# Reordering the first two items of each attention across four engines

## The chip, the cores and the metric

One Trainium2 chip, eight cores, one program on all of them. Each core holds four of the 32 sequences and does the whole network for them; the cores exchange nothing. The metric is the device time of the slowest core in microseconds (us), over repeated executions. TensorE is the matmul engine (PE in the profile, PEld its weight loads), VectorE is DVE, ScalarE is ACT, GpSimd is POOL, and SyncE (SP) issues the DMAs.

## What is computed

Four residual blocks on `x` (32 x 128 tokens x 128), each behind a layer norm:

```python
x = x + xattn(layernorm(x), ctx, L0 weights)      # 16 heads of 64, 77 context rows of 96
x = x + moe(layernorm(x), L0 weights)             # 16 routed experts, 4 of them per token
x = x + xattn(layernorm(x), ctx, L1 weights)
x = x + ffn(layernorm(x), L1 weights)             # self-attention and 8 gated experts
# xattn: q = x@Wq; k = ctx@Wk; v = ctx@Wv
#        out = softmax(q k^T / 8) v @ Wo + bo
```

The change lies in the two `xattn` blocks, called attention 0 and attention 1 here.

## The kernel before, in words

Wq and Wk are multiplied together per head, and the product with the context gives "keys" for each pair of heads: eight pairs p = 0 to 7, each of two PSUM banks. A keys pair is two 32-bit parts: ScalarE copies the rounded high part out of PSUM (`keys`, L1116), and VectorE subtracts it from PSUM for the low part (`keys_lo`, L1536; counted in `kp_lo`). `KEYS_AT` says which banks a pair uses. "Values" are context times Wv, one bank for each of eight items; ScalarE copies them out (L1121).

An attention works through eight items (a batch of 128 tokens with one half of the heads: items 0 and 1 use keys 0 to 3, items 2 and 3 keys 4 to 7, and so on again for the second pair of batches). An item j passes through these steps:

- TensorE `scores` (L80 to L82) into two banks, then VectorE `maxima` (L1476) and `below_maxima` (L1483, counted in `sub`), which subtracts and writes to SBUF;
- ScalarE `exps` (L1125), then VectorE `sums` (L1489) and the reciprocal (L1491);
- GpSimd `normed` (L1921) in two halves of four heads;
- TensorE `weights_T` (L540) transposes them, half by half, into banks 4 and 5; ScalarE copies each half to `pT` (L1131, counted in `t_sb`);
- TensorE `attended` (L560) multiplies with the values; the result in bank 6 is copied to `oT` (L1496 on VectorE, L1136 on ScalarE: `attended_on_act` says where).

Each engine runs an order written out by hand: `slot(L, k, ...)` for k = 0, 1, ... does what belongs to items k, k-1 and k-2, with extra work put in by `x0_fill`, `x1_fill`, `x0_before`, `x0_after`, `x1_before`, `x1_after`. An engine never passes an instruction that waits. In attention 0 before the change:

- ScalarE: keys 4 and 5, exponential 0, the high part of the second half of Wv (`split_raw`, L1097), keys 6 and 7, exponential 1, values 0 and 1; then `pT` 0, values 2, values 3, exponential 2; then `pT` 1, values 4, exponential 3, values 5; then `pT` 2, values 6, exponential 4.
- VectorE: item 0's maxima and subtraction, keys-low 4 and 5, item 1's maxima and subtraction, sums 0, keys-low 6 and 7, sums 1, item 2's maxima and subtraction, the layer-norm statistics of the second pair of batches (`moments(0, 1)`, L1448 and L1451), the copy of attended item 0, the normalising of that pair (L1456), sums 2 and so on.
- TensorE: scores 0, keys 4 and 5, scores 1, keys 6 and 7, values 0 and 1, four filler matmuls (`keep_clock`, L430), `weights_T(0)`, scores 2, values 2, `attended(0)`, values 3, `weights_T(1)`, scores 3, two token transposes, values 4, `attended(1)`, values 5, `weights_T(2)`, scores 4, values 6.
- GpSimd: the two low parts of Wv (L1914), the output bias added to x (L1908), `normed(0)`, `normed(1)`, the second pair's reciprocal standard deviation (L1898 and L1900), `normed(2)`. SyncE loads the next Wv and Wo when both low parts are done.

`weights_T(0)` writes banks 4 and 5, in which keys 7 stand, so it waits for all eight low parts:

```python
if j == 0:
    pe.wait_ge(K["kp_lo"], (NCH, 2 * NCH)[L])      # NCH = 8
```

In attention 1 the keys are nearly all done by then. There ScalarE copies both halves of `pT` 0 and then takes exponential 1; VectorE normalises the second pair of batches (`normalise(2, 1)`) right behind item 1's subtraction, ahead of sums 1; and GpSimd does `normed(0)`, a low part of an expert weight (`w_lo(0)`, L1914), `normed(1)`.

Of the kernel before, what the change touches and what calls it, by code (L numbers as in the profile page):

```python
# [37 lines left out]
HI8 = H // 2  # L38
KEYS_AT = (2, 0, 4, 2, 4, 6, 0, 4)
WQ_BANK = ((0, 7), (0, 1))  # L40
# [55 lines left out]
def attended_on_act(L, j):  # L96

    return L == 1 and j != ITEMS - 2

# [70 lines left out]
def network(nc, a, out):  # L170
    with ExitStack() as ctx:
# [246 lines left out]
        def _(pe):  # L418
# [108 lines left out]
            def weights_T(L, j):  # L527

                S = X[L]
                for odd in range(2):  # L530
                    pe.wait_ge(S["norm"], 2 * j + odd + 1)
                    need(pe, S["t_sb"], 2 * j - 1 + odd)
                    if j == 0:

                        pe.wait_ge(K["kp_lo"], (NCH, 2 * NCH)[L])
                    if odd:

                        need(pe, *bank5_filled(L, j + 1))
                    for m in range(HALF):
                        last = T.transpose(bank(4 + odd, NK, P, m * P), prob[:, j % 3, HALF * odd + m], ident[:])  # L540
                    last.then_inc(S["t_psum"], 1)
# [117 lines left out]
            def x0_fill(k, ahead):  # L659
# [19 lines left out]
                if k == 1:  # L679

                    pe.wait_ge(X[0]["sub"], 1)
                    keys(0, 6, KEYS_AT[6])
                    pe.wait_ge(K["kp_lo"], 5)
                    keys(0, 7, KEYS_AT[7])
                    pe.wait_ge(K["kp_lo"], 6)
                    for n in range(2):
                        values(0, n, values_bank(0, n))
                    pe.wait_ge(X[0]["sub"], 2)
                    keep_clock(4, 3)
                if k in WT_BEHIND:  # L690
# [399 lines left out]
        def _(act):  # L1090
# [8 lines left out]
            def halves(t, piece, rows):  # L1099
                return t[0:rows, piece * BANK:(piece + 1) * BANK]  # L1100
# [25 lines left out]

            def weights_T(L, j):
                for odd in range(2):
                    act.wait_ge(X[L]["t_psum"], 2 * j + odd + 1)
# [8 lines left out]
            def slot(L, k, before_exp, after_exp):  # L1138
                if 2 <= k < ITEMS + 2 and (L, k) != (1, 2):
                    weights_T(L, k - 2)  # L1140
                before_exp(k)
                if (L, k) == (1, 1):
                    weights_T(1, 0)
                if 2 <= k < ITEMS + 2 and attended_on_act(L, k - 2):
                    attended(L, k - 2)
                if k < ITEMS:
                    exps(L, k)
                after_exp(k)

# [4 lines left out]
            def x0_before(k):  # L1154
                if k == 0:
                    for p in (4, 5):
                        keys(0, p, KEYS_AT[p])
                if k == 1:
                    for p in (6, 7):
                        keys(0, p, KEYS_AT[p])  # L1160
                if k == 3:
                    tokens_hi(0, 1)
                if (k, True) in VALUES[0]:
                    values(0, VALUES[0][k, True], 5)
                if k == 2:

                    values(0, VALUES[0][k, False], 7)

                if k in (5, 6):
# [5 lines left out]
            def x0_after(k):  # L1175
                if k == 0:
                    split_raw(2, 0, 1, halves(wv_h, 1, CD))
                if k == 1:
                    for n in range(2):
                        values(0, n, values_bank(0, n))  # L1180
                if k > 2 and (k, False) in VALUES[0]:
# [255 lines left out]
        def _(dve):  # L1437
# [65 lines left out]
            def slot(L, k, fill):  # L1503
                if (L, k) == (0, 1):
                    maxima(L, k)
                    below_maxima(L, k)
                if 1 <= k <= ITEMS:
# [4 lines left out]
                if (L, k) == (1, 1):  # L1512
                    keys_lo(1, 7, KEYS1_BANK[7])
                if k < ITEMS and (L, k) != (0, 1):
                    maxima(L, k)
                    below_maxima(L, k)
# [26 lines left out]
            def x0_fill(k, ahead):  # L1543
                if ahead:
                    if k == 2:
                        moments(0, 1, (LD["x"], 16))
                    if k == 3:
# [6 lines left out]
                if k == 0:  # L1554
                    for p in (4, 5):
                        keys_lo(0, p, KEYS_AT[p])
                if k == 2:
                    normalise(0, 1)
# [224 lines left out]
            def x1_fill(k, ahead):  # L1783
                if ahead:
# [6 lines left out]
                    return  # L1791
                if k == 1:
                    normalise(2, 1)
                if k == 2:
# [96 lines left out]
        def _(pool):  # L1891
            G = nc.gpsimd

            def rstds(st, pr):
# [5 lines left out]
                G.tensor_tensor(rstd[:, bs], var_eps[:, bs], minus_half[:], ALU.pow).then_inc(LN["rstd"], 1)  # L1900

            def bias_added(L, pr):

# [29 lines left out]
            low_part(2, 0, 0, wv_h, wv_l, CD, 0)  # L1933
            low_part(2, 0, 1, wv_h, wv_l, CD, 0)
            bias_added(0, 0)
            for k in range(1, ITEMS + 1):
                normed(0, k - 1)
                if k == 2:
                    rstds(0, 1)
                if k == 3:  # L1940
                    bias_added(0, 1)
# [29 lines left out]
            for k in range(1, ITEMS + 1):  # L1971
                if k == 7:
                    rstds(3, 0)
                normed(1, k - 1)
                if k == 7:
                    pool.wait_ge(LN["xn"], 3 * NB + PAIR)
# [64 lines left out]
```

## Time and profile before

| | us |
|---|---|
| time, median of 3 runs (205.32 to 205.64) | 205.44 |
| the profiled execution | 205.14 |
| its span (slowest core, first to last instruction) | 203.4 |
| spans of the eight cores | 201.7 to 203.4 |
| PE busy in the span | 191.6 (94%) |
| DVE, ACT, POOL busy | 155.2, 130.3, 72.8 |
| PE's share of the chain that ended last | 68% |
| DVE's, ACT's and POOL's share of it | 15%, 7%, 2% |

All rows are of core 5, the slowest. Attention 0 takes from about 18 to 65 us of the span, attention 1 from about 100 to 142 us. In a row of the chain the first number is when a piece of the chain began and the second how long the chain ran through it. In a row of a timeline they are the start of the first instruction of the group and its busy time. An instruction's pipeline overlaps the next one's by about 0.1 us, so the next often starts before the one ahead has ended. The bracket at the end is the idle time of the engine before it, with what ended it.

### The profile page before, as it was taken

The numbers are of one execution on the slowest core, as the hardware profiler recorded it, in microseconds if no ns is written. First come the engines' busy times: TensorE is split into PE (matmuls) and PEld (weight loads), VectorE is DVE, ScalarE is ACT, GpSimd is POOL, SyncE is SP. The second block draws the span as 40 slices with busy tenths as digits, with TensorE's granted clock in tenths as the row PEclk, the third lists the DMA queues.
The fourth block names the chain that finished last, engine by engine and source line by source line (L and its number), as shares of the span: only waits on it lengthen the run. The fifth ranks groups of instructions, "written<-read, shape, count | busy, mean of one in ns | idle before, by whom it ended". The sixth has DMA issues, their size and how long they took to land.

```text
span 203.4 us, 3871 instructions; the slowest of 8 cores (201.7 to 203.4 us)
## 1 busy us (share of the span) xinstructions
PE 191.6 (94%) x1376; PEld 157.3 (77%) x1376; DVE 155.2 (76%) x329; ACT 130.3 (64%) x252; POOL 72.8 (36%) x93
## 2 busy tenths in 40 slices
PE   7788989999999998999998999999999999999994
PEld 2477867789989895666875889888998979887773
DVE  0277978787784899886789786774587888999984
ACT  2266947565570679683667886566399789866630
POOL 0012545255240103643406968585200006432220
PEclk9999999999999999999999999999999999999999
DMA  5999741000033000000042203303403008100001
GB/s 85 244 255 210 187 141 49 2 0 5 0 103 106 0 3 0 0 0 2 16 92 83 91 24 94 101 7 103 106 0 104 5 4 231 79 0 2 0 0 52
DMA packets 16565, 13.15 MB, mean 65 GB/s; under 512 B 3625, under 2 KB 14451, under 8 KB 16419
## 3 DMA queue, kind: packets, MB, share of 16 engines
q1 hardware_dynamic: 16547, 12.91, 24.4%
q8 instruction: 11, 0.18, 0.4%
q14 instruction: 7, 0.06, 0.1%
HBM read 12.63 MB, written 0.28 MB: 63 GB/s over the span
## 4 chain that ended last, share of the span: by engine, by line
PE 68%; DVE 15%; ACT 7%; DMA 3%; issue 3%; POOL 2%; SPq 1%; DVEq 0%
PE banks L80 13%; PE banks L81 11%; PE banks L82 11%; PE banks L590 7%; PE banks L560 7%; PE banks L540 6%; DMA ctx_raw<-in_ctx 3%; DVE kp_l L1536 2%; PE banks L484 2%; DVE x_prob L1483 2%; PE banks L651 1%; DVE x_mx L1476 1%; ACT x_pT L1131 1%; DVE f_w_l L1702 1%; PE banks L471 1%
## 5 line engine op out<-in xcount | busy, mean ns | idle before, releaser
L1921 POOL TENSOR_TENSOR x_prob<-x_prob,x_ri 128x308 f32<-128x308 f32 x32 | 21.7, 699 | 26.4 <-DVE x_ri L1491 26.3
L1342 ACT ACTIVATE f_h<-banks,f_cols 128x256 f32<-128x256 f32 (+1 forms) x48 | 24.5, 547 | 6.7 <-PE banks L82 5.9
L1781 DVE TENSOR_TENSOR f_hl<-f_h,f_hh 128x512 fp32r<-128x512 f32 x32 | 22.8, 722 | 3.1 <-ACT f_hh L1349 1.7
L2003 POOL TENSOR_TENSOR f_acc<-f_acc,f_part 128x256 f32<-128x256 f32 (+1 forms) x10 | 11.4, 1141 | 35.2 <-ACT f_acc L1395 19.4
L1131 ACT COPY x_pT<-banks 77x512 f32<-77x512 f32 x32 | 17.1, 582 | 8.0 <-PE banks L540 7.8
L80 PE MATMUL banks<-f_hh,f_w_h 128*128 128x256 f32 (+1 forms) x58 | 20.7, 356 | 1.1 <-POOL f_hl L1952 0.5
L80 PE MATMUL banks<-xh,f_w_h 128*128 128x256 f32 (+1 forms) x58 | 20.4, 352 | 0.6 <-ACT f_h L1208 0.4
L81 PE MATMUL banks<-xl,f_w_h 128*128 128x256 f32 (+1 forms) x58 | 19.3, 334 | 0.0
L81 PE MATMUL banks<-f_hl,f_w_h 128*128 128x256 f32 (+1 forms) x58 | 19.3, 332 | 0.0
L82 PE MATMUL banks<-f_hh,f_w_l 128*128 128x256 f32 (+1 forms) x58 | 19.2, 331 | 0.0
L82 PE MATMUL banks<-xh,f_w_l 128*128 128x256 f32 (+1 forms) x58 | 19.2, 331 | 0.0
L540 PE MATMUL banks<-ident,x_prob 128*77 128x128 f32 x128 | 17.5, 276 | 1.6 <-POOL x_prob L1921 1.4
L560 PE MATMUL banks<-x_pT,v 77*64 77x128 f32 x256 | 17.5, 279 | 0.5 <-ACT x_pT L1131 0.5
L540 PEld LDWEIGHTS banks<-ident,x_prob 128*77 128x77 f32 x128 | 14.5, 147 | 4.1 <-POOL x_prob L1921 3.6
L560 PEld LDWEIGHTS banks<-x_pT,v 77*64 77x64 f32 x256 | 13.6, 136 | 4.1 <-issue 2.1
L590 PE MATMUL banks<-wo,x_oT 128*128 128x128 f32 x128 | 16.5, 280 | 0.0
L1476 DVE TENSOR_REDUCE x_mx<-banks 128x8 f32<-128x616 f32 x16 | 12.5, 784 | 4.5 <-PE banks L82 4.5
L590 PEld LDWEIGHTS banks<-wo,x_oT 128*128 128x128 f32 x128 | 15.1, 192 | 1.0 <-issue 1.0
L80 PEld LDWEIGHTS banks<-f_hh,f_w_h 128*128 128x128 f32 x58 | 10.9, 188 | 6.3 <-issue 2.0
L1489 DVE TENSOR_REDUCE x_rs<-x_prob 128x8 f32<-128x616 f32 x16 | 12.5, 783 | 2.8 <-ACT x_prob L1125 2.7
L1125 ACT ACTIVATE x_prob<-x_prob 128x616 f32<-128x616 f32 x16 | 11.5, 718 | 4.6 <-DVE x_prob L1483 4.5
L1116 ACT CAST kp_h<-banks 128x616 fp32r<-128x616 f32 x16 | 10.8, 677 | 5.0 <-PE banks L82 4.9
(234 smaller groups left out, 491.7 us busy)
## 6 DMA issues: line engine op xcount, KB each, us to landing
raw<-in_L_ffn_W SPq DMA_DIRECT2D x8, 512.0 KB, 4.4
wo<-in_L_xattn_Wo SPq DMA_DIRECT2D x2, 512.0 KB, 7.8
f_gb<-gates_by_expert SPq DMA_DIRECT2D x2, 512.0 KB, 5.6
f_gb<-gates_by_expert SPq DMA_DIRECT2D x1, 1024.0 KB, 8.7
raw<-in_L_xattn_Wv SPq DMA_DIRECT2D x2, 384.0 KB, 6.4
raw<-in_L_xattn_Wq SPq DMA_DIRECT2D x2, 256.0 KB, 5.9
f_h<-in_L_ffn_up_w SPq DMA_DIRECT2D x1, 512.0 KB, 8.5
f_h<-in_L_ffn_down_w SPq DMA_DIRECT2D x1, 512.0 KB, 5.8
```

The source lines that it names most:

```text
L80: pe.matmul(out, a_hi, b_hi, start=first, stop=False)
L81: pe.matmul(out, a_hi, b_lo, start=False, stop=False)
L82: return pe.matmul(out, a_lo, b_hi, start=False, stop=last)
L540: last = T.transpose(bank(4 + odd, NK, P, m * P), prob[:, j % 3, HALF * odd + m], ident[:])
L560: last = T.matmul(ps[DH * odd:DH * (odd + 1), at:at + P], v[:, b, h * DH:(h + 1) * DH], pT[:, j % 2, HALF * odd + m], start=True, stop=True)
L590: last = T.matmul(bank(WO_BANK[b], P, P), oT[:, c, b % PAIR], wo[L][:, c * P:(c + 1) * P], start=c == 0, stop=c == NCH - 1)
L1131: S_.copy(pT[:, j % 2, HALF * odd:HALF * (odd + 1)].rearrange("k m t -> k (m t)"), bank(4 + odd, NK, BANK)).then_inc(X[L]["t_sb"], 1)
L1342: last = S_.activation(h1[:, s % RING1, hs], bank(s % 2, P, hs.stop - hs.start, hs.start), ACT.Relu, bias=cols[:, c:c + 1])
L1476: x_steps[L].link(V.tensor_reduce(mx[:, j % 2].rearrange("p (o m) -> p o m", o=2), sim_ps(j), AX_X, ALU.max))
L1489: x_steps[L].link(V.tensor_reduce(rs[:, j % 2], prob[:, j % 3], AX_X, ALU.add))
L1781: V.tensor_tensor(hl1[:, b], h1[:, b], hh1[:, b].bitcast(F32), ALU.subtract).then_inc(M["h_lo"], 1)
L1921: G.tensor_tensor(prob[:, j % 3, hs], prob[:, j % 3, hs], ri[:, j % 2, hs].unsqueeze(2).broadcast_to([P, HALF, NK]), ALU.mult).then_inc(X[ ...
```

## The change

- VectorE, attention 0: item 1's maxima and subtraction move behind sums 0 and keys-low 6 and 7; the second pair's statistics move ahead of sums 1; the copies of attended items 0 and 1 leave.
- ScalarE, attention 0: exponential 0 goes ahead of keys 5; keys 6 goes ahead of the second Wv high part; values 0 and 1 and `pT` 0 go ahead of exponential 1; attended item 0 is copied between values 2 and values 3, and attended item 1 ahead of exponential 3.
- TensorE, attention 0: keys 6 and 7 change banks (`KEYS_AT`), so that `weights_T(0)` waits for seven low parts, and keys 6 waits for keys-low 4. The four filler matmuls go.
- GpSimd, attention 0: the second low part of Wv and the bias go behind `normed(0)`, and the second pair's standard deviation ahead of `normed(1)`.
- Attention 1: ScalarE takes exponential 1 between the two halves of `pT` 0; GpSimd instead of VectorE normalises the second pair, between `normed(0)` and `w_lo(0)`.

```diff
-KEYS_AT = (2, 0, 4, 2, 4, 6, 0, 4)
+KEYS_AT = (2, 0, 4, 2, 4, 6, 4, 0)
 def attended_on_act(L, j):
-    return L == 1 and j != ITEMS - 2
+    return j < 2 if L == 0 else j != ITEMS - 2
...
# TensorE
-                        pe.wait_ge(K["kp_lo"], (NCH, 2 * NCH)[L])
+                        pe.wait_ge(K["kp_lo"], (NCH - 1, 2 * NCH)[L])
                 if k == 1:
+                    pe.wait_ge(K["kp_lo"], 5)
+                    keys(0, 6, KEYS_AT[6])
                     pe.wait_ge(X[0]["sub"], 1)
-                    keys(0, 6, KEYS_AT[6])
-                    pe.wait_ge(K["kp_lo"], 5)
                     keys(0, 7, KEYS_AT[7])
...
-                    pe.wait_ge(X[0]["sub"], 2)
-                    keep_clock(4, 3)
# ScalarE
-                if 2 <= k < ITEMS + 2 and (L, k) != (1, 2):
+                if 2 <= k < ITEMS + 2 and k != 2:
                     weights_T(L, k - 2)
                 before_exp(k)
+                if (L, k) == (0, 1):
+                    weights_T(0, 0)
                 if (L, k) == (1, 1):
-                    weights_T(1, 0)
+                    weights_T(1, 0, (0,))
                 if 2 <= k < ITEMS + 2 and attended_on_act(L, k - 2):
                     attended(L, k - 2)
+                if (L, k) == (0, 2):
+                    values(0, VALUES[0][2, False], 7)
                 if k < ITEMS:
                     exps(L, k)
+                if (L, k) == (1, 1):
+                    weights_T(1, 0, (1,))
                 after_exp(k)
             def x0_before(k):
                 if k == 0:
-                    for p in (4, 5):
-                        keys(0, p, KEYS_AT[p])
+                    keys(0, 4, KEYS_AT[4])
                 if k == 1:
-                    for p in (6, 7):
-                        keys(0, p, KEYS_AT[p])
+                    keys(0, 6, KEYS_AT[6])
+                    split_raw(2, 0, 1, halves(wv_h, 1, CD))
+                    keys(0, 7, KEYS_AT[7])
+                    for n in range(2):
+                        values(0, n, values_bank(0, n))
...
-                if k == 2:
-                    values(0, VALUES[0][k, False], 7)
             def x0_after(k):
                 if k == 0:
-                    split_raw(2, 0, 1, halves(wv_h, 1, CD))
-                if k == 1:
-                    for n in range(2):
-                        values(0, n, values_bank(0, n))
+                    keys(0, 5, KEYS_AT[5])
# VectorE
-                if (L, k) == (0, 1):
-                    maxima(L, k)
-                    below_maxima(L, k)
                 if 1 <= k <= ITEMS:
                     sums(L, k - 1)
...
-                if k < ITEMS and (L, k) != (0, 1):
+                if k < ITEMS:
                     maxima(L, k)
                     below_maxima(L, k)
             def x0_fill(k, ahead):
                 if ahead:
-                    if k == 2:
-                        moments(0, 1, (LD["x"], 16))
...
+                if k == 1:
+                    moments(0, 1, (LD["x"], 16))
             def x1_fill(k, ahead):
...
-                if k == 1:
-                    normalise(2, 1)
# GpSimd
+            def normalise(st, pr):
+                pool.wait_ge(LN["rstd"], NPAIR * st + pr + 1)
+                for b in range(PAIR * pr, PAIR * (pr + 1)):
+                    G.tensor_scalar(xn[:, b], xb(b), mv[:, b, 0:1], rstd[:, b:b + 1], ALU.subtract, ALU.mult).then_inc(LN["xn"], 1)
             rstds(0, 0)
             low_part(2, 0, 0, wv_h, wv_l, CD, 0)
-            low_part(2, 0, 1, wv_h, wv_l, CD, 0)
-            bias_added(0, 0)
             for k in range(1, ITEMS + 1):
-                normed(0, k - 1)
                 if k == 2:
                     rstds(0, 1)
+                normed(0, k - 1)
+                if k == 1:
+                    low_part(2, 0, 1, wv_h, wv_l, CD, 0)
+                    bias_added(0, 0)
...
                 normed(1, k - 1)
+                if k == 1:
+                    normalise(2, 1)
```

## Rows read from the trace of the kernel before

**Rows 1.** The chain that ended last, attention 0: start, length, engine and line.
```profile
21.08 0.71 DVE kp_l L1536
...
24.13 0.71 DVE x_rs L1489
...
24.87 0.21 DVE x_ri L1491
...
25.15 1.36 POOL x_prob L1921 x2
...
31.20 0.58 ACT v L1121
31.79 0.62 ACT x_prob L1125
32.40 0.97 ACT x_pT L1131 x2
...
33.41 0.46 PE banks L80
```

**Rows 2.** Timeline of TensorE: the first fillers, and around the first transposes.
```profile
1.46 3.59 PE L425 MATMUL banks<-xT 128*128 128x512 bf16 x8 [1.46 <-DVE xT L1862]
...
24.79 1.09 PE L430 MATMUL banks<-wv_h,cT_h 96*128 96x512 f32 x4
26.58 1.07 PE L540 MATMUL banks<-ident,x_prob 128*77 128x128 f32 x8 [0.70 <-POOL x_prob L1921]
```

**Rows 3.** Timeline of VectorE, attention 0.
```profile
24.99 1.45 DVE L1536 TENSOR_TENSOR kp_l<-banks,kp_h 128x616 fp32r<-128x616 f32 x2
...
29.38 0.80 DVE L1483 TENSOR_TENSOR x_prob<-banks,x_mx 128x616 f32<-128x616 f32 x1
30.09 0.48 DVE L1448 BATCH_NORM_STATS2 bn<-x 128x6 f32<-128x128 f32 x2
30.61 0.25 DVE L1451 BATCH_NORM_AGGREGATE mv<-bn 128x2 f32<-128x6 f32 x2
```

**Rows 4.** Timeline of ScalarE, attention 0.
```profile
21.08 0.68 ACT L1116 CAST kp_h<-banks 128x616 fp32r<-128x616 f32 x1 [0.17 <-PE banks L82]
...
35.02 0.72 ACT L1125 ACTIVATE x_prob<-x_prob 128x616 f32<-128x616 f32 x1
...
36.80 1.07 ACT L1131 COPY x_pT<-banks 77x512 f32<-77x512 f32 x2
```

**Rows 5.** Timeline of GpSimd, attention 0.
```profile
22.96 1.30 POOL L1914 TENSOR_TENSOR wv_l<-raw,wv_h 96x512 fp32r<-96x512 f32 x1 [2.35 <-ACT wv_h L1097]
24.22 0.74 POOL L1908 TENSOR_TENSOR x<-x,bo 128x256 f32<-128x256 f32 x1
...
31.20 0.70 POOL L1900 TENSOR_TENSOR rstd<-var_eps,minus_half 128x2 f32<-128x2 f32 x1
```

**Rows 6.** The chain that ended last, attention 1.
```profile
107.33 1.33 PE banks L540 x8
...
109.27 0.63 ACT x_prob L1125
...
109.92 0.81 DVE x_rs L1489
```

**Rows 7.** Timeline of VectorE, attention 1.
```profile
107.91 0.80 DVE L1483 TENSOR_TENSOR x_prob<-banks,x_mx 128x616 f32<-128x616 f32 x1
108.62 0.90 DVE L1456 TENSOR_SCALAR xn<-x,mv,rstd 128x128 f32<-128x128 f32 x2
```

**Rows 8.** Timeline of GpSimd, attention 1.
```profile
107.90 1.28 POOL L1914 TENSOR_TENSOR f_w_l<-raw,f_w_h 128x512 fp32r<-128x512 f32 x1
```

**Rows 9.** Stretches: from and to, length, busy time by engine, granted clock, DMA.
```profile
24.80:31.00 6.20, 5.50 (x41) 3.97 (x40) 4.89 (x13) 2.70 (x6) 2.94 (x6) 1.00 0.58 143
...
45.00:62.00 17.00, 17.00 (x171) 15.33 (x171) 13.28 (x28) 9.50 (x18) 6.17 (x9) 1.00 0.12 37
```

**Rows 10.** DMA issues: size of one, median us from issue to landing.
```profile
raw<-in_L_xattn_Wv SPq DMA_DIRECT2D x2, 384.0 KB, 6.4
```

More of the change, by code:

```diff
@@ L1125, in exps, with weights_T @@
                 S_.activation(prob[:, j % 3], prob[:, j % 3], ACT.Exp, scale=DH ** -0.5).then_inc(X[L]["exp"], 1)
-            def weights_T(L, j):
-                for odd in range(2):
+            def weights_T(L, j, odds=(0, 1)):
+                for odd in odds:
                     act.wait_ge(X[L]["t_psum"], 2 * j + odd + 1)
```

## The prediction

> **What bounds the kernel now.** I read the table first, then the chain of waits inside each attention, then each engine's timeline there, engine against engine. Over the span the bound is TensorE (94% busy, 68% of the chain), but not in the first items of an attention. Between 20 and 34 us the chain runs through VectorE, GpSimd and ScalarE and touches TensorE only where it has been waiting [rows 1]. TensorE stood idle 0.70 us before the first transposes, behind four filler matmuls that took another 1.09 [rows 2]; exponential 2 waited on ScalarE for values 3, whose copy held the chain from 31.20 to 31.79 [rows 1] although item 2's subtraction was done at 29.38 + 0.80 = 30.18 [rows 3]; and values 4 waited until 33.41 for the second `pT` copies [rows 1]. Later, from 45 to 62 us, TensorE is busy 17.00 of 17.00 us [rows 9]: nothing waits there, so a gain made ahead of it shifts the rest, and so would a loss. Attention 1 has the same pattern: first transposes at 107.33, `pT` 0, exponential 1 from 109.27 on the chain, sums 1 at 109.92 [rows 6].
>
> **Attention 0, worked forward from 21.08,** where item 0's subtraction and keys-low 4's start meet; up to there nothing changes. Semaphores between engines cost 0.02 to 0.07 us (reciprocal's end 25.08 to `normed` 25.15 [rows 1]). I take the lengths in which one VectorE instruction follows the next: a keys-low 0.71, a reduction 0.82 with its link, a reciprocal 0.12 to the next start (0.21 to its end), a subtraction 0.80 to its end [rows 1, 3, 6].
>
> - *Exponential 0 ahead of keys 5.* The exponential now runs at 21.1, so keys 5's high part moves from 21.08 to 21.1 + 0.62 = 21.7 and ends, with its 0.68, at 22.4 [rows 1, 4]. Keys-low 4 ends at 21.8 as before; VectorE then idles 0.65 us until keys-low 5 at 22.44.
> - *Sums 0 next.* Sums 0 at 23.16, reciprocal 23.98 to 24.2. `normed(0)` runs 24.26 to 25.6 against 25.15 to 26.5 [rows 1]: 0.9 us earlier, as item 1's maxima and subtraction (1.5) left its path and the idle 0.65 came in.
> - *Bank swap.* Keys-low 6 ends at 24.9. `weights_T(0)` needs that one, the first half of `normed(0)` (24.26 + 0.68 = 24.94) and an engine that ends values 1 at about 25.0. It starts at 25.05 against 26.58 [rows 2], and its second half at 25.7. Before it also needed keys-low 7, which ended at 24.99 + 1.45 = 26.44 [rows 3]. The fillers' 1.09 us lay inside that wait, so their removal by itself is worth nothing. Keys 6's new wait for keys-low 4 costs TensorE some 0.2 us, with scores 1 ahead and values 0 behind it, and that is given back before 25.0. Keys 7's wait for item 0's subtraction is long met.
> - *What pays for it: item 1.* Its maxima and subtraction come behind keys-low 7: 22.44 + 0.72 + 0.94 + 0.72 + 0.71 + 0.82 + 0.80 = 27.15, where it was 24.13 [rows 1]. So exponential 1 starts at 27.2, 3.0 us late, and ends at 27.9. `pT` 0 stands ahead of it on ScalarE and is done at 26.95, so it doesn't hold it up. The statistics (0.48 + 0.25 and their link, 0.77 [rows 3]) fill VectorE's wait for exponential 1, 27.07 to 27.84, so they cost nothing; without that cover they would cost 0.77.
> - *Item 2.* Sums 1 at 27.9, reciprocal to 28.95, maxima 2 at 28.9, subtraction 2 from 29.65 to 30.45: 0.27 later than before. Yet exponential 2 starts with it at 30.5, as attended item 0 (about 29.0) and values 3 (29.9 to 30.4) have been copied by then. Before it ended at 31.79 + 0.62 = 32.41 [rows 1]; now at 31.2. That is 1.2 us.
> - *GpSimd.* Behind `normed(0)` stand the low part of Wv (1.30), the bias (0.74), and the standard deviation (0.70, with a shorter addition ahead of it), done at 28.9 against `normed(1)`'s start at 29.0 [rows 5]. The low part ends at 26.9 and values 2 wants it at 27.0; both fit with 0.1 us to spare. `weights_T(1)` then waits 0.1 and 0.25 us for the halves of `normed(1)`.
> - *Queue of SyncE.* The next Wv and Wo are issued behind that low part, at 27 instead of 24.3 [rows 5]. Wv lands in about 6.4 us [rows 10], at 34, and is first used two slots behind the `pT` copies of 36.80 [rows 4]: at least 3 us of cover.
> - *Items 1 and 2 on.* `pT` 1 moves with exponential 2, so values 4 starts at 32.2 instead of 33.41 (1.2 us). `attended(1)` is done at 34.15; its copy now stands on ScalarE ahead of exponential 3, which so starts at 34.65 against 35.02 [rows 4], a gain of only 0.4. Behind it come values 5 (35.3) and `pT` 2 at 35.75 against 36.80: 1.05 us. Values 6 waits for that, and from it on TensorE runs on without a gap. I take **1.0 us** for attention 0.
>
> The bounds of this part: if every hand-over costs what the cheapest row shows, the 1.2 us of values 4 is kept (1.2); if the three places with 0.1 us of slack each slip by a semaphore or two, and ScalarE's copy of attended item 1 pushes further, some 0.4 is lost (0.6).
>
> **Attention 1.** Item 1's subtraction ends at 107.91 + 0.80 = 108.71 [rows 7], but exponential 1 waited behind the second `pT` half, which came only when `weights_T(0)` was done at 108.66 [rows 6]. Taken between the halves it starts at 108.74 instead of 109.2 and ends 0.43 us earlier. VectorE is free, since `normalise(2, 1)` (0.90 [rows 7]) has left; it would otherwise have ended at 109.52, just when sums 1 now starts (109.49). So the move to GpSimd is worth 0.03 there, and sums 1 comes 0.43 earlier than 109.92. The second `pT` half ends at 109.95 instead of 109.27. `attended(0)` waits for it, but it waited before for the token transposes behind the normalising, until 109.95 too, so this is free.
>
> No row shows a two-scalar operation on GpSimd. By width, the 308 columns of a `normed` half (0.68) give 0.28 for each 128 columns, 0.6 for two; from above, the 0.70 of the power row, which has two columns, for each: 1.4 [rows 1, 5]. I take 0.8, nearer the plain arithmetic. `normed(0)` ends at 107.9 where `w_lo(0)` started [rows 8], so the tokens are ready between 108.5 and 109.3, and TensorE comes to them at 109.2. `w_lo(0)` (1.28) then ends by 110.6 at the latest, where `normed(1)` now wants to start. Nothing is lost up to 1.4 us. The gain is **0.4 us**, with bounds of 0 (the price above 1.8) and 0.45.
>
> **Sum.** 1.0 + 0.4 = 1.4 us. The profiled execution has 205.14 us, 1.7 of it outside its span; it becomes 203.7, and its span 202.0. It lies 0.3 under the median, so from 205.44 I forecast **204.0 us**, by the bounds of both parts 203.8 to 204.85.
>
> **Rivals.** No change that can be told is within 0.2%, or 0.4 us, here.
>
> 1. *Both gains, 204.0.* Range 203.6 to 204.5. For it: the working starts from hand-overs that the rows show, and behind it TensorE has no gap to swallow the shift [rows 9].
> 2. *One gain only partly, 204.5 to 205.0.* Item 1 now comes 3.0 us late and every piece between keys-low 5 and exponential 2 follows the last with at most 0.1 us of slack. Half a microsecond more there, on VectorE or GpSimd, leaves 0.5 + 0.4 in all, 204.55; attention 1's gain alone would be 205.0.
> 3. *The change doesn't do what it says: no change, 205.4.* Either the later item 1 eats what the earlier item 0 wins (1 us more on the path between 22.4 and 30.5, for instance if keys 5 came later still) and the GpSimd normalising takes over 1.8 us; each has to happen.
> 4. *Slower, by the clock.* The fillers go, and transposes, waits and short products follow. If TensorE fell from 2.4 to 1.2 GHz, matmuls would take about twice as long: the first eight fillers, behind an idle engine, took 3.59 us, 0.45 each, and four later ones 1.09, 0.27 each [rows 2]. The stretch from 24.8 to 31 holds 5.50 us of matmuls [rows 9]; all of it at the low rate would add some 5, so 204.0 + 5 = 209. It decides from 1.4 us of such work (no change), and from 1.9 us on the kernel is measurably slower. Against it: that stretch had 0.70 us idle and a granted clock of 1.00, which is 2.4 GHz [rows 9], and by my working it now has four or five waits of 0.1 to 0.3 us, together about 1.0.
>
> The Trainium skill has a rule that speaks for the fourth ("TensorE: Matmul & The Clock Gate", Part 4: PE-mode transpose): transposes don't count as activity for the full clock in the way products do. The trace doesn't bear it out as a danger here: from 45 to 62 us the transposes run among the products at 1.00 [rows 9]. By the rule alone the time would be the fourth's 209.
>
> **How the numbers follow.** Chances: first 0.63, second 0.17, third 0.09, fourth 0.07, more gain than forecast, under 203.6, 0.04. Faster by over 0.2% is 0.63 + 0.17 + 0.04 = 0.84, within 0.2% 0.09, slower 0.07. The range that holds eight in ten takes the first and second: 203.5 to 205.0.
>
> **What would show it.** In the profile after: first transposes at about 25.05; item 1's subtraction ended at about 27.15; exponential 2 from 30.5; values 4 at 32.2; `pT` 2 at 35.75; the 45 to 62 us pattern 1.0 us earlier with no gap; in attention 1 everything 1.0 earlier, and from sums 1 on 1.4. GpSimd's two normalising instructions should take under 1.4 us together, and the granted clock should stay at 1.00. The prediction is wrong if `normed(1)` or exponential 2 start later than 29.5 and 31.0, if values 4 or 6 wait for something other than `pT`, or if the clock falls.

## The result and the profile after

The kernel after takes 203.95 us (median of 10 runs, 203.13 to 221.61) beside 206.29 for the kernel before (10 runs, 205.32 to 209.12). A run in which a die shows a clearly lower clock than the other, as the one of 221.61 does with 0.82 to 0.92, is left out of the ratios here and below. The ratio is 0.9895, 95% interval 0.9866 to 0.9925: 1.05% faster, where 0.7% was forecast. The slowest core of the profiled run is core 1, span 202.1 us.

A core's head, up to the first `scores`, varies by some 2 us from core to core and run to run (16.6 to 18.9 us in these two profiles). So all stages below are counted from the start of scores 0 on the same core. That is 18.26 on the core shown of before (core 5) and 18.88 on the one shown of after (core 1): 0.62 is taken off an after time to put it on the clock of the prediction. From scores 0 to the span's end all eight cores of before take 185.0 to 185.15 us, and all eight of after 183.2 to 183.3: **1.8 us less**, where 1.4 was forecast.

The chain of waits of after in attention 0 (start, length, engine, what) answers to [rows 1]:

```profile
30.43 1.30 PE banks L540 x8
...
32.83 0.46 PE banks L80
...
34.83 0.59 ACT x_oT L1134
35.41 0.34 ACT x_prob L1123
...
36.39 1.08 ACT x_pT L1129 x2
37.47 0.04 issue
37.52 0.46 PE banks L80
```

Up to 32.8 it has left VectorE, GpSimd and ScalarE for TensorE. Only between 34.83 and 37.52 does it still run through ScalarE. The timelines behind it: TensorE's first transposes, which no longer show an idle time ahead [rows 2]; VectorE's item 1 and 2 subtractions [rows 3]; exponentials 1 to 3 and `pT` 1 and 2 on ScalarE [rows 4]; GpSimd [rows 5].

```profile
25.64 1.31 PE L540 MATMUL banks<-ident,x_prob 128*77 128x128 f32 x8
...
30.41 1.32 PE L540 MATMUL banks<-ident,x_prob 128*77 128x128 f32 x8
...
32.41 0.38 PE L444 MATMUL banks<-ident,xn 128*128 128x128 f32 x2
32.83 0.46 PE L80 MATMUL banks<-wv_h,cT_h 96*77 96x512 f32 x1
```

```profile
23.06 0.80 DVE L1532 TENSOR_TENSOR kp_l<-banks,kp_h 128x616 fp32r<-128x616 f32 x1 [0.65 <-ACT kp_h L1114]
...
26.96 0.80 DVE L1482 TENSOR_TENSOR x_prob<-banks,x_mx 128x616 f32<-128x616 f32 x1
27.68 0.48 DVE L1447 BATCH_NORM_STATS2 bn<-x 128x6 f32<-128x128 f32 x2
...
28.54 0.80 DVE L1488 TENSOR_REDUCE x_rs<-x_prob 128x8 f32<-128x616 f32 x1
...
30.28 0.80 DVE L1482 TENSOR_TENSOR x_prob<-banks,x_mx 128x616 f32<-128x616 f32 x1
```

```profile
27.79 0.72 ACT L1123 ACTIVATE x_prob<-x_prob 128x616 f32<-128x616 f32 x1 [0.23 <-DVE x_prob L1482]
...
31.11 0.72 ACT L1123 ACTIVATE x_prob<-x_prob 128x616 f32<-128x616 f32 x1
31.74 1.05 ACT L1129 COPY x_pT<-banks 77x512 f32<-77x512 f32 x2
...
35.31 0.72 ACT L1123 ACTIVATE x_prob<-x_prob 128x616 f32<-128x616 f32 x1
...
36.39 1.07 ACT L1129 COPY x_pT<-banks 77x512 f32<-77x512 f32 x2
```

```profile
28.79 0.71 POOL L1894 TENSOR_TENSOR rstd<-var_eps,minus_half 128x2 f32<-128x2 f32 x1
29.66 1.36 POOL L1921 TENSOR_TENSOR x_prob<-x_prob,x_ri 128x308 f32<-128x308 f32 x2 [0.16 <-DVE x_ri L1490]
```

Stretches (from and to, length, then busy time and count of PE, PEld, DVE, ACT and POOL, granted clock, DMA share, GB/s): scores 0 to values 6, first of before, then of after with the later stretch that answers to [rows 9].

```profile
18.26:37.92 19.66, 18.65 (x134) 15.24 (x135) 16.71 (x33) 13.19 (x24) 9.73 (x14) 1.00 0.45 121
```

```profile
18.88:37.52 18.64, 18.50 (x131) 14.44 (x131) 15.68 (x32) 14.54 (x26) 9.24 (x13) 1.00 0.57 145
45.00:61.60 16.60, 16.60 (x168) 14.92 (x168) 12.99 (x27) 9.49 (x18) 6.16 (x9) 1.00 0.14 42
```

TensorE idled 19.66 - 18.65 = 1.01 us in this stretch and idles 0.14 now. The stretch is 1.02 shorter: 0.87 of idle time has gone and 0.15 of busy time. The fillers' 1.09 are gone, but most of it is taken up again by pieces that take longer now: the first transposes, which begin before their second half is ready, take 1.31 instead of 1.07, the second 1.32 instead of 1.04, and from scores 0 to the end of values 1, with the new wait of keys 6, it is 25.64 - 18.88 = 6.76 instead of 24.79 - 18.26 = 6.53. The clock stays at 1.00, and from 45 us on TensorE is busy throughout, as before.

Attention 1, by the chain [rows 6] and by GpSimd's timeline [rows 8]:

```profile
107.51 0.81 DVE x_prob L1482
108.32 0.02 issue
108.35 0.73 ACT x_prob L1123
109.08 0.03 issue
109.10 0.80 DVE x_rs L1488
```

```profile
107.53 1.57 POOL L1900 TENSOR_SCALAR xn<-x,mv,rstd 128x128 f32<-128x128 f32 x2
109.07 1.27 POOL L1914 TENSOR_TENSOR f_w_l<-raw,f_w_h 128x512 fp32r<-128x512 f32 x1
110.31 1.35 POOL L1921 TENSOR_TENSOR x_prob<-x_prob,x_ri 128x308 f32<-128x308 f32 x2
```

Exponential 1 starts 0.03 behind its subtraction. The two normalising instructions take 1.57 us on GpSimd.

The two attentions give 1.02 and 0.43. The remaining 0.35 is in the last block, 45 us behind attention 1's first items: the residual of hidden chunk 6 (`f1_lo(6)`, VectorE, `f_hl`). Its high part comes from ScalarE, as the `f_hh` lines show (core 0 of before, then core 0 of after):

```profile
157.58 0.62 ACT L1349 CAST f_hh<-f_h 128x512 fp32r<-128x512 f32 x1
```

```profile
158.66 0.69 DVE L1781 TENSOR_TENSOR f_hl<-f_h,f_hh 128x512 fp32r<-128x512 f32 x1 [0.78 <-PE banks L82]
```

```profile
157.13 0.62 ACT L1348 CAST f_hh<-f_h 128x512 fp32r<-128x512 f32 x1
```

```profile
157.86 0.69 DVE L1777 TENSOR_TENSOR f_hl<-f_h,f_hh 128x512 fp32r<-128x512 f32 x1 [0.43 <-ACT f_hh L1348]
```

Before it starts 158.66 - 158.20 = 0.46 behind its operand, after 157.86 - 157.75 = 0.11. So it is on all eight cores of both; the expectations below call this difference 0.34. Neither the edits nor the prediction touch this block.

### The profile page after: what moved, and what is told of

It is laid out like the page before. It is cut to its first block, busy times and chain, and to the rows that moved or that the text cites. A ratio compares the mean times of both kernels' runs of the same rounds, so it can differ in the third digit from the quotient of the medians.

```text
span 202.1 us, 3863 instructions; the slowest of 8 cores (200.8 to 202.1 us)
## 1 busy us (share of the span) xinstructions
PE 191.8 (95%) x1372; PEld 156.5 (77%) x1372; DVE 153.2 (76%) x325; ACT 131.7 (65%) x254; POOL 74.2 (37%) x95
## 4 chain that ended last, share of the span: by engine, by line
PE 71%; DVE 12%; ACT 7%; DMA 3%; issue 2%; POOL 1%; SPq 1%; DVEq 0%
PE banks L80 15%; PE banks L81 12%; PE banks L82 12%; PE banks L590 7%; PE banks L560 7%; PE banks L540 6%; DMA ctx_raw<-in_ctx 3%; PE banks L484 2%; DVE kp_l L1532 1%; PE banks L651 1%; ACT x_prob L1123 1%; DVE x_prob L1482 1%; DVE f_w_l L1698 1%; DVE x_mx L1475 1%; ACT kp_h L1114 1%
## 5 line engine op out<-in xcount | busy, mean ns | idle before, releaser
L540 PE MATMUL banks<-ident,x_prob 128*77 128x128 f32 x128 | 18.0, 277 | 0.5 <-POOL x_prob L1921 0.5
L1532 DVE TENSOR_TENSOR kp_l<-banks,kp_h 128x616 fp32r<-128x616 f32 x16 | 12.6, 789 | 2.4 <-ACT kp_h L1114 2.3
```

The source lines that it names most:

```text
L1532: V.tensor_tensor(pair_sb(kp_l, p), pair_ps(b), pair_sb(kp_h, p).bitcast(F32), ALU.subtract).then_inc(K["kp_lo"], 1)
```

## The experiments

Eleven kernels. Us from the start of scores 0, median of the cores, to the first transposes (T 0), to attention 0's first Wo product (Wo), to attended item 1 of attention 1 (att. 1), to the residual above, its lateness behind its operand, and to the span's end; then the timed ratio to before with its 95% interval.

| kernel | T 0 | Wo | att. 1 | residual | late | end | ratio |
|---|---|---|---|---|---|---|---|
| before | 8.32 | 25.76 | 95.95 | 141.70 | 0.46 | 185.1 | 1 |
| after | 6.76 | 24.73 | 94.49 | 139.89 | 0.11 | 183.25 | 0.9895 (0.9866 to 0.9925) |
| att0_alone | 6.76 | 24.73 | 94.91 | 140.32 | 0.11 | 183.65 | 0.9937 (0.9912 to 0.9963) |
| att1_alone | 8.33 | 25.77 | 95.52 | 140.95 | 0.11 | 184.3 | 0.9961 (0.9934 to 0.9987) |
| before_pad4 | 8.33 | 25.78 | 95.96 | 141.34 | 0.10 | 184.6 | 0.9969 (0.9947 to 0.9992) |
| after_pad4 | 6.77 | 24.73 | 94.49 | 140.23 | 0.47 | 183.5 | 0.9910 (0.9877 to 0.9943) |
| before_no_filler | 8.32 | 25.76 or 27.24 | 95.94 or 97.4 | 141.7 or 143.17 | 0.46 | 185.1 or 186.55 | 1.0045 (1.0018 to 1.0072) |
| after_no_swap | 7.43 | 25.04 | 94.81 | 140.23 | 0.11 | 183.55 | 0.9898 (0.9854 to 0.9941) |
| copy1_on_vector | 6.76 | 24.55 | 94.28 | 139.71 | 0.11 | 183.05 | 0.9872 (0.9830 to 0.9915) |
| norm_on_vector | 6.76 | 24.73 | 94.48 | 139.89 | 0.10 | 183.25 | 0.9912 (0.9882 to 0.9943) |
| item1_first | 8.28 | 26.10 | 95.85 | 141.27 | 0.11 | 184.6 | 0.9984 (0.9950 to 1.0019) |
| item1_first_filler | 8.28 | 26.11 | 95.86 | 141.26 | 0.10 | 184.6 | 0.9965 (0.9935 to 0.9996) |
| scores2_early | 6.76 | 24.55 | 94.74 | 140.25 | 0.11 | 183.65 | 0.9926 (0.9885 to 0.9968) |

The ratios' intervals are some 0.6% wide; between kernels that differ by a few tenths of a us the columns decide, as they agree within 0.1 us from core to core, the ends within 0.15. Ends of cores whose granted clock dips near the end of the span are left out (cores 4 to 7 of the last three kernels, 6 and 7 of att1_alone, 4 and 5 of before_pad4).

**One attention alone, and where the third part comes from.** The kernel after, with attention 1 undone:

```diff
-                    weights_T(1, 0, (0,))
+                    weights_T(1, 0)
                     ...
-                    weights_T(1, 0, (1,))
 # and normalise(2, 1) from GpSimd back to VectorE
```

> The kernel after with attention 1 as it was before (second pT half ahead of exponential 1, the normalising of the second token pair on VectorE). My theory: attention 0 is worth 1.0 us by itself, attention 1 0.4, and a further 0.4 comes from one late residual in the last block, which was 0.34 us behind its operand before and is on time after; that residual is VectorE's instruction 316 before (semaphore instructions counted), 312 after, 314 here. If its lateness goes with the place in VectorE's program, it is on time here too, and the span is 1.4 us shorter than before. Rival: the late residual goes with the time at which attention 1 ends; then it is late here, and the span is 1.0 shorter. Second rival: the parts are not separate, and attention 0 by itself gives under 0.8.

The kernel before with those lines the other way round:

> The kernel before with attention 1's edits alone (exponential 1 between the two halves of pT 0, the normalising of the second token pair on GpSimd). My theory: 0.4 us in attention 1, seen as exponential 1 starting 0.4 to 0.5 earlier and values and scores behind attended 1 0.4 earlier; the late residual of the last block is instruction 314 on VectorE here; if its lateness goes with the place, it is on time and the span is 0.8 shorter than before; if not, 0.4 shorter. Rival: attention 1's gain needs attention 0's and is under 0.2 by itself.

Attention 0 alone brings Wo from 25.76 to 24.73, all of its 1.0; attention 1 alone brings attended 1 from 95.95 to 95.52, its 0.43. The parts are separate. In both the residual is on time, and both ends gain about 0.4 more than their attention (1.45 and 0.8). So it does not go with the time at which attention 1 ends.

**Four instructions that do nothing.** To before, and to after, with a tile of four columns for them:

```diff
+        pad = sb("pad", [P, 4])
 ...
             V.memset(zeros, 0.0).then_inc(C["warm"], 1)
+            for i in range(4):
+                V.memset(pad[:, i:i + 1], 0.0)
```

> The kernel before with four one-column memsets more on VectorE in its first idle microseconds; nothing needs them. Theory of the place in the program: the residual that was late as VectorE's instruction 316 is now 320 and on time, the lateness falls on one four places earlier, where 0.4 us of idle time follows and hides it, and the span is 0.3 to 0.4 us shorter than before. Rival (timing of operands, of a product or of a transfer): nothing changes, within 0.1 us, and the residual is late by 0.34 as before.

> The kernel after with four one-column memsets more on VectorE in its first idle microseconds. Theory of the place in the program: the residual is instruction 316 again, as in the kernel before, starts 0.34 us late, and the span is 0.3 to 0.4 us longer than that of the kernel after. Rival (timing): no change, within 0.1 us.

The same line on core 0, first of before with the four, then of after with the four:

```profile
159.19 0.69 DVE L1782 TENSOR_TENSOR f_hl<-f_h,f_hh 128x512 fp32r<-128x512 f32 x1 [0.43 <-ACT f_hh L1350]
```

```profile
159.16 0.69 DVE L1778 TENSOR_TENSOR f_hl<-f_h,f_hh 128x512 fp32r<-128x512 f32 x1 [0.80 <-PE banks L82]
```

The lateness has changed sides: with four useless instructions before has its residual 0.36 us earlier on every core and after 0.34 later. The ends follow, 0.5 earlier and 0.25 later, and at Wo and attended 1 both are where they were. So the third part belongs to the place of this instruction in VectorE's program (late as number 316, semaphore instructions counted; on time as 312, 313, 314 and 320), and the releaser named in the idle column (a product on TensorE) was not its cause. The number alone isn't enough. The residual stands right behind a semaphore instruction, and it is between these two that 0.42 us pass instead of 0.07; where number 316 is an instruction that follows the one ahead without a wait, it isn't held up (in before_pad4 it is the residual of chunk 5, which starts 0.45 behind the start of its cast there, as in before).

What holds it up isn't shown. An instruction packet of 8 KB on queue q14 passes near that place: on core 0 at about 159.6 in before, 158.1 in before_pad4, 159.0 in after and 159.8 in after_pad4. In twelve of the thirteen kernels it starts between 0.03 and 0.36 us behind VectorE's number 317 on every core, whether the residual is late or not; in before_pad4 it starts 0.41 behind on core 0, and 0.26 to 0.55 ahead on the other seven. By the Trainium skill ("DMA: Bandwidth & Descriptors", Queues, rings and completion order) refills are among what row 14 of the queues carries, and the trace agrees in so far as it calls that packet an instruction packet. That the packet is VectorE's isn't shown either.

**The fillers.** The kernel before without them:

```diff
-                    pe.wait_ge(X[0]["sub"], 2)
-                    keep_clock(4, 3)
```

> The kernel before without the four filler matmuls ahead of the first transposes, and without their wait for item 1's subtraction. My prediction: they lay inside the wait for normed(0), so nothing changes: first transposes 8.31 us behind the start of scores 0 as before, TensorE idle 1.8 instead of 0.7 ahead of them, time within 0.1 us of before. First rival: TensorE's own work was the bound there, and the end comes up to 1.09 us earlier. Second rival: without them the clock falls in the stretch of transposes and short products behind, and the end comes 1 to 5 us later.

The second rival came true, on three of the eight cores. Core 0, where it did, by timeline and stretches (columns as above):

```profile
25.02 1.79 PE L540 MATMUL banks<-ident,x_prob 128*77 128x128 f32 x8 [1.64 <-POOL x_prob L1919]
26.46 0.61 PE L80 MATMUL banks<-kp_h,xh 128*128 128x308 f32 x1
26.87 0.46 PE L81 MATMUL banks<-kp_l,xh 128*128 128x308 f32 x1
```

```profile
24.90:26.90 2.00, 1.88 (x10) 1.91 (x11) 0.88 (x2) 0.64 (x2) 1.05 (x3) 0.58 1.04 390
26.90:31.00 4.10, 4.10 (x29) 3.08 (x29) 2.55 (x7) 1.11 (x2) 0.55 (x2) 0.79 1.08 240
```

Core 1, where it did not:

```profile
25.89 1.07 PE L540 MATMUL banks<-ident,x_prob 128*77 128x128 f32 x8 [1.63 <-POOL x_prob L1919]
26.72 0.39 PE L80 MATMUL banks<-kp_h,xh 128*128 128x308 f32 x1
26.95 0.30 PE L81 MATMUL banks<-kp_l,xh 128*128 128x308 f32 x1
```

After the same idle time the granted clock of core 0 is 0.58 over the next 2 us, which is mostly the lower of the two levels (1.2 GHz), and 0.79 over 4.1 more; a scores product takes 0.46 instead of 0.30. Core 1 stays at 2.4 GHz. The three cores reach Wo about 1.5 us late and the end 1.45 late, and since the slowest core counts, the kernel is 0.45% slower than before.

One profile shows one execution, but each execution's result lists the mean granted clock of every core. In the profiled one the three cores have 0.990 or 0.991 and the others 0.997 or more. Over all ten executions 27 of the 80 cores stand at 0.992 or less: none in the fastest (205.52, where the median of before is 205.58), two to four in each of the others. In the 18 executions of before beside them none is under 0.996. A mean doesn't say where in the span the clock fell, and on another chip 7 of 224 cores of before, all of them among cores 4 to 7, have one as low. Here the amount is that of the three cores traced, and it comes with the edit. The fillers did not only lie in a wait: they held the clock.

**VectorE's order, without and with fillers.** The kernel after with item 1's maxima and subtraction ahead of sums 0 again:

```diff
             def slot(L, k, fill):
+                if (L, k) == (0, 1):
+                    maxima(L, k)
+                    below_maxima(L, k)
                 if 1 <= k <= ITEMS:
                     sums(L, k - 1)
 ...
-                if k < ITEMS:
+                if k < ITEMS and (L, k) != (0, 1):
                     maxima(L, k)
```

> The kernel after with item 1's maxima and subtraction of attention 0 ahead of sums 0 again on VectorE, and still without fillers. From the kernel after I work out: sums 0 and normed(0) 1.5 us later, first transposes 8.2 to 8.3 behind the start of scores 0 instead of 6.76, TensorE idle 1.3 to 1.5 us ahead of them. Theory (the fillers held the clock, and after could drop them because that idle time went too): on some cores the granted clock falls at the transposes, as without fillers in the kernel before, and their end comes 1 to 1.5 us later than on the others; where it holds, the end is 0.4 to 0.9 later than after. Rival: the clock falls only together with the old bank order or the old queue of ScalarE; then no core shows it.

And with the fillers' two lines put back:

> The same with the four filler matmuls back in their place. Theory: the clock holds at 1.00 on all cores in the stretch of the first transposes, and the end is 0.4 to 0.9 later than after on every core: that is what sums 0 ahead of item 1 is worth by itself, of attention 0's 1.0. Rival: the end is within 0.2 of after, and the order on VectorE is worth nothing but the saving of the fillers; second rival: 1.0 later, and that order is all of it.

TensorE's idle time ahead of the first transposes is 1.36 us without fillers (core 1) and 0.42 with them (core 2):

```profile
25.87 1.32 PE L540 MATMUL banks<-ident,x_prob 128*77 128x128 f32 x8 [1.36 <-POOL x_prob L1924]
```

```profile
25.59 1.32 PE L540 MATMUL banks<-ident,x_prob 128*77 128x128 f32 x8 [0.42 <-POOL x_prob L1926]
```

In the profiled execution the clock held behind 1.36 us on all eight cores, and the two kernels' marks are the same. Over the other executions the clocks differ. Without fillers eight of 72 cores, in five executions of nine, have a mean clock about 0.008 below the others of their die (0.990 to 0.992 on cores 0 to 3; 0.983 to 0.985 on cores 4 to 7, where before itself has 0.988 to 0.993). With fillers it is one of 80, and in 20 executions of before beside them none. So the theory's first half seems to have come true in some executions, though no trace shows where in the span, and more rarely than behind the 1.63 us of the kernel before without fillers. The kernel after, with next to no idle time there, has one such core in 72. The second half missed: with the clock held, the order is worth 26.10 - 24.73 = 1.37 at Wo, above the 0.4 to 0.9 expected and above the second rival's 1.0, and more than the whole of attention 0. All its other edits without it end 0.34 later than before (26.10 against 25.76). The kernel after with only the fillers put back wasn't run, so their removal has no price of its own in the new order.

**The bank swap.** The kernel after with keys 6 and 7 in their old banks and order:

```diff
-KEYS_AT = (2, 0, 4, 2, 4, 6, 4, 0)
+KEYS_AT = (2, 0, 4, 2, 4, 6, 0, 4)
 ...
-                        pe.wait_ge(K["kp_lo"], (NCH - 1, 2 * NCH)[L])
+                        pe.wait_ge(K["kp_lo"], (NCH, 2 * NCH)[L])
```

> The kernel after with keys 6 and 7 in the banks and the order that they had before, so that the first transposes wait for the residual of keys 7 again. My prediction's working: that residual ends 0.7 us behind that of keys 6, so the first transposes come 0.6 us later (7.4 instead of 6.76 behind the start of scores 0), pT 0 and exponential 1 0.4 to 0.6 later, and the end 0.4 to 0.6 later. Rival: the slack behind the transposes (a subtraction that comes late anyway) takes it up, and the end moves by less than 0.2.

First transposes 0.67 later, as worked out; Wo and the end 0.3 later, under the 0.4 to 0.6 expected. So half of the swap's gain is lost to the slack behind, more than I had put down.

**The copy of attended item 1.**

```diff
-    return j < 2 if L == 0 else j != ITEMS - 2
+    return j < 1 if L == 0 else j != ITEMS - 2
```

> The kernel after with attended item 1 of attention 0 copied on VectorE again, which idles there for 1.26 us; ScalarE's copy of 0.48 ahead of exponential 3 goes. By my prediction's reading (pT 2 holds values 6, and that copy holds pT 2) exponential 3 starts 0.5 earlier, pT 2 0.2 to 0.4 earlier, and the end comes 0.2 to 0.4 earlier. Rival, from the trace after: TensorE idles only 0.14 us from scores 0 to values 6, so its own work is the bound and at most 0.1 is to be had.

ScalarE's timeline of this kernel (core 1, scores 0 at 18.27):

```profile
33.81 0.72 ACT L1123 ACTIVATE x_prob<-x_prob 128x616 f32<-128x616 f32 x1
35.11 0.58 ACT L1119 COPY v<-banks 77x512 f32<-77x512 f32 x1 [0.59 <-PE banks L82]
35.59 1.07 ACT L1129 COPY x_pT<-banks 77x512 f32<-77x512 f32 x2
```

Exponential 3 starts 35.31 - 18.88 - (33.81 - 18.27) = 0.89 earlier, more than either expected, `pT` 2 0.19 earlier, since the copy of values 5 now waits for TensorE, and the end comes 0.2 earlier on every core. That lies between the two expectations, at the low end of the first. It is the fastest kernel here, 1.28% below before; that it is 0.2 below after is read from the cores' traces, not from the timed medians, whose intervals overlap.

**The normalising of attention 1.** From GpSimd back to VectorE, with the split `pT` copies kept:

```diff
 # VectorE, x1_fill                     # GpSimd
+                if k == 1:             -                if k == 1:
+                    normalise(2, 1)    -                    normalise(2, 1)
```

> The kernel after with attention 1's normalising of the second token pair on VectorE again (0.90 us there before, 1.57 on GpSimd after). My prediction: it would have ended 0.03 us behind the point where sums 1 starts, so the end moves by 0.0 to 0.1 later. First rival: the move was worth the larger part of the 0.4, and the end comes 0.2 to 0.4 later. Second rival: the 1.57 us on GpSimd hold up the low part of the weights and normed(1) by 0.2, and without them the end comes 0.1 to 0.2 earlier.

No difference (94.48 against 94.49). The 0.43 is all the exponential's place between the copies.

**An attempt on what is left in attention 1,** built on copy1_on_vector:

```diff
+                if (L, k) == (1, 2):
+                    scores(L, k)
                 if 2 <= k < ITEMS + 2:
                     weights_T(L, k - 2)
 # keep_clock(3, 0) out; on VectorE maxima(1, 2) ahead of sums(1, 1)
```

> The kernel after with attended item 1 of attention 0 copied on VectorE, and in attention 1 the scores of item 2 ahead of the first transposes (in place of three fillers) and its maxima in VectorE's 0.79 us gap ahead of sums 1. Theory: exponential 2 of attention 1 starts 0.4 to 0.7 earlier, pT 1 0.4 earlier, attended 1 only 0.17 earlier, as TensorE's scores 3 stand ahead of it; the end is 0.1 to 0.2 earlier than with the copy on VectorE alone (183.05 us from scores 0), that is 182.85 to 182.95. Rival: attention 1 has slack later that takes it up, no change. Second rival: the first transposes come later behind scores 2, exponential 1 waits for pT 0's first half, and the end comes up to 0.2 later.

Against copy1_on_vector it loses 0.45 at attended 1 and 0.6 at the end. The scores of item 2 need all the keys' residuals, and TensorE waits for the last one ahead of them (core 1):

```profile
105.49 0.38 PE L80 MATMUL banks<-kp_h,xh 128*128 128x308 f32 x1 [0.79 <-DVE kp_l L1533]
...
106.42 1.04 PE L540 MATMUL banks<-ident,x_prob 128*77 128x128 f32 x8
```

So the first transposes of attention 1 start 88.85 behind scores 0 instead of 87.85. That is the second rival, by a wait that its expectation had left out, and at more than the 0.2 that it allowed.

## Why the prediction held, and where it did not

**Attention 0: 1.0 forecast, 1.02 measured.** The marks hold to 0.05 us: first transposes 25.05 forecast, 25.02 measured; item 1's subtraction ended 27.15, 27.14; exponential 2 30.5, 30.49; values 4 32.2, 32.21; exponential 3 34.65, 34.69; `pT` 2 35.75, 35.77. Lengths taken from rows of the same engine were enough for this. One wait is not what the working said: values 4 was to wait for `pT` 1, but its copies and TensorE's own token transposes both end at 32.79 (31.74 + 1.05 and 32.41 + 0.38), 0.04 ahead of values 4, and the chain runs through TensorE there. By these rows a faster ScalarE alone would have gained nothing at that point; that the two meet is luck. The forecast also named what holds the last of the gain back, the copy on ScalarE; moving that copy gives 0.2.

**The step that failed is the fillers'.** The prediction said that they lay inside the wait, so that their removal by itself is worth nothing. By itself it is worth -0.45%: the clock falls on some cores, in nine executions of ten. In the change it is all but free because VectorE's order takes the idle time away with it. The slower rival's mechanism exists, then, at a price of 1.45 us on the cores where it strikes (5 was put down), and it did not apply here: 0.14 us of idle time is left where 1.01 was. The rule on transposes that was cited for it is neither shown nor ruled out behind an idle time, where products slow down together with the transposes (before_no_filler); among products transposes run at 1.00.

**Attention 1: 0.4 forecast, 0.43 measured, with one term mis-sized.** Exponential 1 and sums 1 stand where they were put: 107.73 and 108.48 on the clock of before, 107.74 and 108.49 forecast with attention 0's shift. The normalising on GpSimd was put at 0.8 us, with 1.4 as the upper bound, and takes 1.57. Both bounds came from operations with one tensor and a broadcast or a power; two per-partition scalars cost 0.79 for each 128 columns. So "nothing is lost up to 1.4" was exceeded: `normed(1)` starts at 110.31 behind the low part, 0.18 later than its reciprocal (109.93 + 0.20) would let it. That costs nothing all the same, because attended 1 waits for `pT` 1, which stands behind exponential 2 on ScalarE. The move itself, forecast at 0.03, is worth 0.0.

**The sum missed a third term.** 1.4 us was forecast for the span and 1.8 came. The rest, 0.35 to 0.4, is the late residual of the last block. No view of before pointed to it as something that a change elsewhere could move; its idle time was charged to a product. So the gain was forecast too small: 204.0 of 205.44 is a ratio of 0.993, against 0.9866 to 0.9925 measured. That 204.0 lies so close to the 203.95 of these runs is luck: the kernel before has 206.29 in them, 0.85 above the 205.44 that the forecast started from, and the larger gain makes up for it.

## What to carry to other kernels

Before removing fillers that seem to lie inside a wait, ask whether that wait itself goes; if it stays, the clock may not, on some cores and in some executions only, and the slowest core counts. One profile can miss it, so compare the mean clock of every core over several executions. Where a few tenths of a microsecond appear or vanish far from an edit, compare each engine's instruction with the end of its operands, and pad the engine's program by a few harmless instructions to see whether its place in the program is what matters. And once TensorE's idle time in a stretch is used up (1.01 to 0.14 us here), reorderings on the other engines have little more to give there.

## What the runs showed of the hardware

- One VectorE instruction, right behind a semaphore instruction, starts 0.35 us late or on time according to its number in VectorE's program, on all cores and in every profile: 316 late, 312 to 314 and 320 on time.
- After 1.63 to 1.64 us of idle time TensorE's clock fell on three cores of eight in the profiled execution, and over ten executions 27 cores of 80 have a mean that fits this; after 1.36 us none of eight, and eight of 72; with fillers in these gaps none of 144 (the kernel before beside the first) and one of 80. The two gaps ran on different chips. What decides between the cores isn't settled.
- A subtraction and multiplication with two per-partition scalars on 128 x 128 elements takes 0.79 us on GpSimd; VectorE takes 0.90 for the two of them where they stood [rows 7].
